# Eight-core post-LN transformer layer: how the V projection begins (half blocks first, later x blocks queued as V moves on, V bias first, fourteen V slots in K's buffers)

**Profile.** How to read it: one execution, slowest core, us unless ns; L and a number is a source line. 1 busy time by engine, 2 the same in 40 slices (tenths; PEclk the granted TensorE clock), 3 DMA queues, 4 the chain that set the end, 5 groups by cost and what they waited for, 6 DMA issues and landing times.

```text
span 3698.8 us, 47687 instructions; the slowest of 8 cores (3677.1 to 3698.8 us)
## 1 busy us (share of the span) xinstructions
PE 3404.4 (92%) x16016; PEld 1551.7 (42%) x16016; DVE 1609.6 (44%) x2350; ACT 1046.3 (28%) x1416; POOL 245.0 (7%) x410
## 2 busy tenths in 40 slices
PE   3999999999998556999999899999999999899997
PEld 1443444444444222444444344444444444344443
DVE  1305777777775362333333433323233333533314
ACT  0042666776677321111111111102111111111101
POOL 0000000000000130000000000000100000000000
PEclk8999999999999877999999999999999999999999
DMA  9272321221110875545544444574544444444563
GB/s 164 81 150 66 76 39 27 42 41 31 35 26 14 164 205 108 91 68 93 91 82 86 78 82 89 91 156 95 97 75 83 88 86 83 82 82 84 92 131 86
DMA packets 207132, 318.34 MB, mean 86 GB/s; under 512 B 96019, under 2 KB 141204, under 8 KB 203444
## 3 DMA queue, kind: packets, MB, share of 16 engines
q0 software_dynamic: 56880, 210.56, 32.3%
q1 hardware_dynamic: 150020, 104.73, 12.2%
HBM read 465.77 MB, written 50.79 MB: 140 GB/s over the span
## 4 chain that ended last, share of the span: by engine, by line
PE 84%; DVE 6%; DMA 5%; issue 3%; ACT 1%; SPq 1%; DVEq 0%; ACTq 0%; POOLq 0%
PE ps L490 40%; PE ps L519 12%; PE ps L431 7%; PE ps L414 7%; PE ps L572 6%; PE ps L448 5%; PE ps L386 4%; PE ps L368 2%; DVE Mparts L789 1%; DMA x_scr<-x2t 1%; ACT PT L640 1%; DMA V_scr<-Vstag 1%; DVE masked L783 1%; DMA id_bf<-ident 1%; SPq L1161 1%
## 5 line engine op out<-in xcount | busy, mean ns | idle before, releaser
L490 PE MATMUL ps<-Tm,Rw 128*128 128x512 bf16 x3072 | 687.3, 380 | 7.2 <-DVE Rw L881 7.2
L640 ACT ACTIVATE PT<-ps 128x1024 bf16<-128x1024 f32 (+1 forms) x720 | 574.3, 816 | 246.7 <-PE ps L431 211.0
L789 DVE TENSOR_REDUCE Mparts<-ps 128x1 f32<-128x1024 f32 x384 | 457.5, 1221 | 115.6 <-PE ps L414 113.4
L519 PE MATMUL ps<-Tm,Rw 128*128 128x512 bf16 x2048 | 446.1, 381 | 25.7 <-DMA Tm<-x2fm_scr 22.1
L490 PE MATMUL ps<-bbuf,Rw 128*128 128x512 bf16 x2048 | 457.3, 382 | 12.4 <-DVE tmps L926 12.4
L490 PEld LDWEIGHTS ps<-Tm,Rw 128*128 128x128 bf16 x3072 | 301.4, 98 | 372.6 <-issue 12.7
L490 PE MATMUL ps<-abuf,Rw 128*128 128x512 bf16 x2048 | 453.1, 379 | 1.0 <-DVE tmps L926 1.0
L431 PE MATMUL ps<-Qh,Kh 84*128 84x512 bf16 (+3 forms) x1344 | 374.7, 346 | 32.2 <-ACT PT L640 24.9
L414 PE MATMUL ps<-Kh,Qh 84*128 84x512 bf16 (+1 forms) x1152 | 341.8, 374 | 46.4 <-DVE Mparts L783 23.6
L448 PE MATMUL ps<-PT,Vh 128*65 128x512 bf16 (+3 forms) x1344 | 354.1, 347 | 0.9 <-ACT PT L640 0.7
L519 PEld LDWEIGHTS ps<-Tm,Rw 128*128 128x128 bf16 x2048 | 200.5, 98 | 270.9 <-issue 32.9
(11 more groups left out here) (102 smaller groups left out, 2115.8 us busy)
## 6 DMA issues: line engine op xcount, KB each, us to landing
Rw<-h1q POOLq DMA_DIRECT2D x128, 512.0 KB, 7.4
Rw<-h2q POOLq DMA_DIRECT2D x128, 512.0 KB, 7.7
Rw<-w12q POOLq DMA_DIRECT2D x64, 512.0 KB, 5.2
Rw<-w3q POOLq DMA_DIRECT2D x32, 512.0 KB, 6.1
V_scr<-Vstag SPq DMA_DIRECT2D x64, 130.0 KB, 1.8
Vh<-V_scr SPq DMA_DIRECT2D x16, 520.0 KB
x_fm<-xq POOLq DMA_DIRECT2D x8, 1024.0 KB, 46.4
K_scr<-Kstag SPq DMA_DIRECT2D x16, 512.0 KB, 5.8
```

The costliest lines, as they stand in the source:

```text
L490: mm = e.matmul(bank(dst), Rw[:, w, k, :], rhs(k), start=(fresh and k == 0), stop=(k == 15), skip_group_check=not fresh)
L519: mm = e.matmul(bank(4 * (i % 2) + 2 * w + ts), Rw[:, slot, 8 * w + c, :], T4[:, 8 * ts + c, :], start=(c == 0), stop=(c == 7))
L640: e.activation(PT[ci % NPT][:, 0:w], psum[0:128, r0:r0 + w], ACT.Exp).then_inc(pt_ok, 1)
L789: e.reduce_max(Mparts[:, qt, part:part + 1], bank(b0, n=w), axis=AX.X).then_inc(p1_red, 1)
```

**Timings so far.**

| | before |
|---|---|
| median of 3 runs | 3715.94 us |
| the profiled execution's own time | 3700.31 us |
| its span (slowest core, core 5) | 3698.8 us |
| spans of the eight cores | 3677.1 to 3698.8 us |
| PE busy | 3404.4 us (92%) |
| PE share of the chain that ended last | 84% |
| granted TensorE clock, mean of core 5 | 0.965 |

**Task.**

```
# x is [4, 4096, 1024], H = 16 heads of D = 64
qkv = x @ W_attn + b_attn                 # W_attn [1024, 3072]
q, k, v = split(qkv)                      # reshaped to heads
att = q k^T / sqrt(D) / temperature + alibi bias, causal
y = softmax(att) @ v
x = layernorm(x + y @ W_proj + b_proj)
h = silu(x w1^T * s) * (x w2^T * s)       # 4096 hidden, ternary weights
h = gelu(h h1^T * s); h = gelu(h h2^T * s)
x = layernorm(x + h w3^T * s)
```

**Modification.** The first x block and the first half of Wv are loaded in two halves along the contraction, and the first four units are done in two passes over them. Wv's second half comes third, and x blocks 3 to 7 are queued only when unit 8(t-2) is computed. The bias is the first DMA on SyncE's queue; the scale and the head rows are moved in between the V stores. Vstag becomes fourteen slots that lie in the two Kstag buffers, and the first K eviction waits for all V stores.

```diff
@@ -210,7 +210,7 @@
     Wkq_sb = [sb(A, f"Wkq_sb{i}", [128, 2, 8, 128], BF16) for i in range(3)]
     Kstag = [sb(A, f"Kstag{i}", [128, T], BF16) for i in range(2)]
     Qstag = [sb(A, f"Qstag{i}", [128, NT], BF16) for i in range(2)]
-    Vstag = [sb(A, f"Vstag{i}", [128, 8, 65], BF16) for i in range(4)]
+    Vstag = [Kstag[s // 7][:, 520 * (s % 7):520 * (s % 7) + 520] for s in range(14)]
     bv_bc = sb(A, "bv_bc", [128, C], F32)
     A.close()
     Cs = contextlib.ExitStack()
@@ -272,7 +272,9 @@
     v_ev = sem("v_ev")
     k_st = [sem(f"k_st{i}") for i in range(2)]
     q_st = [sem(f"q_st{i}") for i in range(2)]
-    v_st = [sem(f"v_st{i}") for i in range(4)]
+    v_st = [sem(f"v_st{i}") for i in range(14)]
+    xh_in = [sem(f"xh_in{i}") for i in range(2)]
+    wh_in = [sem(f"wh_in{i}") for i in range(2)]
     mask_in = sem("mask_in")
     other_in = sem("other_in")
     head_in = [sem(f"head_in{i}") for i in range(NSLOT)]
@@ -357,13 +359,22 @@
         e.wait_ge(stage_end, 5 * k)
 
     def pe(e):
-        for u in range(64):
+        for ch in range(2):
+            e.wait_ge(xh_in[ch], 16)
+            e.wait_ge(wh_in[ch], 16)
+            for u in range(4):
+                for c in range(4 * ch, 4 * ch + 4):
+                    mm = e.matmul(bank(4 + u), x_fm[:, 0, c, 128 * u:128 * u + 128],
+                                  Wv_sb[:, 0, c, :], start=(c == 0), stop=(c == 7))
+                if ch == 1:
+                    mm.then_inc(v_mm, 1)
+        for u in range(4, 64):
             t, nh, jt = u // 8, u // 4 % 2, u % 4
-            if jt == 0:
+            if jt == 0 and t > 0:
                 e.wait_ge(x_in[t], 16)
-                e.wait_ge(wv_in[nh], 16)
-            if u >= 4:
-                e.wait_ge(v_ev, u - 3)
+            if u == 4:
+                e.wait_ge(wv_in[1], 16)
+            e.wait_ge(v_ev, u - 3)
             for c in range(8):
                 mm = e.matmul(bank(4 + u % 4), x_fm[:, t, c, 128 * jt:128 * jt + 128],
                               Wv_sb[:, nh, c, :], start=(c == 0), stop=(c == 7))
@@ -610,6 +621,9 @@
 
         def kq_evicted(g):
             kind, oc, j = KQ[g]
+            if g == 0:
+                for s in range(14):
+                    e.wait_ge(v_st[s], 16 * (4 + (s < 8)))
             if j == 0 and oc >= 2:
                 e.wait_ge((k_st if kind == "K" else q_st)[oc % 2], 32 * (oc // 2))
             if g == 8:
@@ -731,29 +745,35 @@
 
     def dve(e):
         n = Tally()
-        e.wait_ge(const_in, 80)
-        e.tensor_scalar_mul(tstat[0:1, 1:2], tstat[0:1, 0:1], 8.0).then_inc(dv, 1)
-        e.wait_ge(dv, n.up())
-        e.reciprocal(tstat[0:1, 2:3], tstat[0:1, 1:2]).then_inc(dv, 1)
-        e.wait_ge(dv, n.up())
-        e.memset(srow_t[:], 1.0).then_inc(dv, 1)
-        e.wait_ge(dv, n.up())
-        e.tensor_scalar_mul(srow_t[:], srow_t[:], tstat[0:1, 2:3]).then_inc(srow_ok, 1)
-        e.wait_ge(sbc_in, 16)
-        e.tensor_scalar_mul(bq_s[:], bq_f[:], sbc[:, 0:1]).then_inc(bqs_ok, 1)
-        for i in range(4):
-            e.memset(Vstag[i][:, :, 64:65], 1.0).then_inc(dv, 1)
+
+        def scale_row():
+            e.wait_ge(const_in, 80)
+            e.tensor_scalar_mul(tstat[0:1, 1:2], tstat[0:1, 0:1], 8.0).then_inc(dv, 1)
+            e.wait_ge(dv, n.up())
+            e.reciprocal(tstat[0:1, 2:3], tstat[0:1, 1:2]).then_inc(dv, 1)
+            e.wait_ge(dv, n.up())
+            e.memset(srow_t[:], 1.0).then_inc(dv, 1)
+            e.wait_ge(dv, n.up())
+            e.tensor_scalar_mul(srow_t[:], srow_t[:], tstat[0:1, 2:3]).then_inc(srow_ok, 1)
+
+        for s in range(14):
+            e.memset(Vstag[s].rearrange("p (h c) -> p h c", c=65)[:, :, 64:65], 1.0
+                     ).then_inc(dv, 1)
             n.up()
         e.wait_ge(dv, n.n)
         e.wait_ge(bv_in, 16)
         for u in range(64):
-            nh = u // 4 % 2
-            if u >= 4:
-                e.wait_ge(v_st[u % 4], 16 * (u // 4))
+            s, nh = u % 14, u // 4 % 2
+            if u >= 14:
+                e.wait_ge(v_st[s], 16 * (u // 14))
             e.wait_ge(v_mm, u + 1)
-            e.tensor_tensor(Vstag[u % 4][:, :, 0:64],
+            e.tensor_tensor(Vstag[s].rearrange("p (h c) -> p h c", c=65)[:, :, 0:64],
                             bank(4 + u % 4).rearrange("p (h c) -> p h c", c=64),
                             bv_bc[:, 512 * nh:512 * nh + 512], ALU.add).then_inc(v_ev, 1)
+            if u == 16:
+                scale_row()
+        e.wait_ge(sbc_in, 16)
+        e.tensor_scalar_mul(bq_s[:], bq_f[:], sbc[:, 0:1]).then_inc(bqs_ok, 1)
 
         e.memset(Mparts[:], NEG).then_inc(dv, 1)
         e.wait_ge(dv, n.up())
@@ -1011,10 +1031,14 @@
             inverse_root(BANKS3[7], 8 * p + 7)
 
     def pool(e):
-        for t in range(2):
-            e.dma_start(out=x_fm[:, t], in_=xq[t]).then_inc(x_in[t], 16)
-            e.dma_start(out=Wv_sb[:, t], in_=wv[t]).then_inc(wv_in[t], 16)
-        for t in range(2, 8):
+        for ch in range(2):
+            cs = slice(4 * ch, 4 * ch + 4)
+            e.dma_start(out=x_fm[:, 0, cs, :], in_=xq[0, :, cs, :]).then_inc(xh_in[ch], 16)
+            e.dma_start(out=Wv_sb[:, 0, cs, :], in_=wv[0, :, cs, :]).then_inc(wh_in[ch], 16)
+        e.dma_start(out=Wv_sb[:, 1], in_=wv[1]).then_inc(wv_in[1], 16)
+        for t in range(1, 8):
+            if t >= 3:
+                e.wait_ge(v_mm, 8 * (t - 2))
             e.dma_start(out=x_fm[:, t], in_=xq[t]).then_inc(x_in[t], 16)
         for oc in range(8):
             if oc >= 3:
@@ -1108,27 +1132,30 @@
                     load_w12(1, w - 3)
 
     def sp(e):
+        e.dma_start(out=bv_bc[:],
+                    in_=b_attn[None, 2 * C:3 * C].broadcast_to([128, C])).then_inc(bv_in, 16)
         e.dma_start(out=scales[:], in_=scales_in[:]).then_inc(const_in, 16)
         e.dma_start(out=tstat[0:1, 0:1], in_=temp[None, :]).then_inc(const_in, 16)
         e.dma_start(out=bq_f[:], in_=bqk_in[:, 0, :]).then_inc(const_in, 16)
         e.dma_start(out=bk_sb[:], in_=bqk_in[:, 1, :]).then_inc(const_in, 16)
         e.dma_start(out=id_bf[:], in_=ident[:]).then_inc(const_in, 16)
-        e.dma_start(out=bv_bc[:],
-                    in_=b_attn[None, 2 * C:3 * C].broadcast_to([128, C])).then_inc(bv_in, 16)
-        e.wait_ge(srow_ok, 1)
-        e.dma_start(out=s_scr[:], in_=srow_t[:]).then_inc(srow_st, 16)
-        e.wait_ge(srow_st, 16)
-        e.dma_start(out=sbc[:], in_=s_scr[:]
-                    .rearrange("a (p b) -> (a p) b", p=128)).then_inc(sbc_in, 16)
-        for h in range(NSLOT):
-            e.dma_start(out=Kh[h][68:84, :], in_=k_other[:]).then_inc(other_in, 16)
-            e.dma_start(out=Qh[h][68:84, :], in_=q_other[:]).then_inc(other_in, 16)
         for u in range(64):
             t, nh, jt = u // 8, u // 4 % 2, u % 4
             r = 512 * t + 128 * jt
             e.wait_ge(v_ev, u + 1)
             e.dma_start(out=V_scr[r:r + 128, 520 * nh:520 * nh + 520],
-                        in_=Vstag[u % 4].rearrange("p h c -> p (h c)")).then_inc(v_st[u % 4], 16)
+                        in_=Vstag[u % 14]).then_inc(v_st[u % 14], 16)
+            if u == 24:
+                e.wait_ge(srow_ok, 1)
+                e.dma_start(out=s_scr[:], in_=srow_t[:]).then_inc(srow_st, 16)
+            if u == 32:
+                e.wait_ge(srow_st, 16)
+                e.dma_start(out=sbc[:], in_=s_scr[:]
+                            .rearrange("a (p b) -> (a p) b", p=128)).then_inc(sbc_in, 16)
+            if u in (36, 40, 44, 48):
+                h = (u - 36) // 4
+                e.dma_start(out=Kh[h][68:84, :], in_=k_other[:]).then_inc(other_in, 16)
+                e.dma_start(out=Qh[h][68:84, :], in_=q_other[:]).then_inc(other_in, 16)
 
         def kq_store(oc):
             for kind, stag, scr, st in (("K", Kstag, K_scr, k_st), ("Q", Qstag, Q_scr, q_st)):
@@ -1168,8 +1195,8 @@
                         in_=recs_sb[:, J, :]).then_inc(rec_st, 16)
             e.wait_ge(rec_st, 16 * (J + 1))
 
-        for i in range(4):
-            e.wait_ge(v_st[i], 16 * 16)
+        for s in range(14):
+            e.wait_ge(v_st[s], 16 * (4 + (s < 8)))
         for h in range(NSLOT):
             load_v(h)
         for oc in range(KQ_FIRST // 12):
```

**After the run.** The edit saved 1.2% of the run time.

| | before | after |
|---|---|---|
| median of all runs | 3712.41 us (4 runs) | 3663.32 us (4 runs) |
| the profiled execution's own time | 3700.31 us | 3659.25 us |
| its span (slowest core) | 3698.8 us | 3657.6 us (core 2) |
| first K matmul, eight cores | 176.3 to 178.3 us | 130.8 to 133.8 us |
| PE busy | 3404.4 us (92%) | 3391.4 us (93%) |

The ratio is 0.988, 95% interval 0.9846 to 0.9914: 1.2%, or about 45 us of 3712.

A forecast was written before the change was run, and what follows sets the result against it. Where the change acts, transfers and not TensorE were taken to bound the kernel. V was to end at 134 us, 43 us earlier: 3716 less 43, less a few us for the profiled execution, gave 3670 us, range 3648 to 3692.

The forecast's parts named there:

- The bound: V stage: transfers, not TensorE, bound it; 67 us are lost to waits and low clock, all on the path.
- four PSUM banks cover K's first eviction: Start of K: its first eviction may wait some us for the last V store, which four PSUM banks cover.
- The step on the slots: V stores: fourteen slots give a store 24 us to land, more than the waits seen before, 17.8 us at the longest.
- the DMA engines are no longer full: During V: a later 1 MB x block comes once per 13.8 us beside 76 to 84 GB/s of stores, leaving engines unfilled.
- Theory E: Forecast for x blocks queued in halves: DMA engines serve two queues packet by packet in turn; V ends at 139 to 146 us.
- The bias and the scale: Start of V: the 0.5 MB bias lands at 10 to 15 us, and no constant or scale is waited for.
- The first loads: Before unit 4 of V: 3 MB of x and Wv, with the bias, are in by about 28 us.
- The 3 us that it added for later stalls: V from 28 us: 480 matmuls take 103 us, plus 3 us for leftover stalls, so V ends at 134 us.
- The rival: Late-queued x blocks take 46.4 us, not 27; five lose 19 us each, 97 in all: 3770 us; no separate chance given.

**Why the prediction was right, and where its reasoning was not.**

The prediction was 3670 us, with 3648 to 3692 as its range; the median was 3663 us. It said that V, which ended at 176.8 us, would end at 134, 43 us sooner. It ended at 132.4 us in the mean of the cores, 44.9 us sooner, and the ratio of 0.988 on 3712 us is 45 us as well, with an interval from 32 to 57 us.

- **The main cause.** V stores had four slots and shared the DMA engines with 11.5 MB of loads queued at once, and while both queues had work the engines moved about as many packets of the one as of the other. In the kernel before, from 50 to 65 us, the two queues moved 288 packets (loads) and 289 (stores and small transfers). With all x blocks queued and fourteen slots they moved 311 and 313 in 15 us, in the mean 7.4 KB each for a load and 0.93 KB each for a store, which is 2.2 stores where V makes 8.7 units. Of the 44.9 us, 36.2 come from the slots and the pacing of the x blocks together: with four slots and all blocks queued V ended at 168.6 us. Fourteen slots store up the units that the queue cannot take; pacing ends the time in which it cannot. With four slots alone V ended 16.9 us later than with the change, with all blocks queued alone 20.0 us later, so they are worth about their sum and neither does the work of the other.
- **The bound.** The prediction said that transfers and not TensorE bound the stage, and that each us of V is a us of the kernel. Right: V ended 67 us later than its 110 us of matmuls need, K and Q came right behind, the first stretch of 576 K and Q matmuls took 124.32 us before and after (core 1), and K started 43 to 47 us sooner on every core. It said that four PSUM banks cover K's first eviction while that waits for the last V store. Right: on core 5 it waited until 135.2 us, 3 us into K, and PE did not stop.
- **The step on the slots compared the wrong numbers.** It said that fourteen slots give a store 24 us to land, more than the waits then seen, 17.8 us at the longest. The 17.8 us were a wait of PE for an eviction. The stores of the kernel before took longer to land: those issued from 35 to 50 us took 28.2 us in the median, and the longest 33.6 us (core 5). In the changed kernel the longest took 18.8 us on core 2 and 23.9 us on core 5, so no eviction waited, but with next to nothing to spare. The same argument would have called pacing needless, and without pacing stores issued from 35 to 50 us took 43.7 us and PE stopped. What counts is how many stores the queue moves until the loads are in, 8.7 by 80 us, plus the slots, against the 34 units that V wants to have made: 11 units short is 19 us, and 20.0 were measured.
- **The engines did stay full.** It said that with the x blocks paced the DMA engines are no longer full. On core 5 their share was 1.00 or more from 20 to 65 us, and 0.76 to 1.02 from there to 125 us. What changed is that the load queue was empty for part of the time: from 35 to 50 us it moved 222 packets, and the stores' queue 1370. That V had no stall in spite of full engines is in part luck.
- **One packet for one.** From 35 to 50 us on core 5 the two queues moved 311 and 313 packets with all blocks queued and fourteen slots, 322 and 325 with four slots, and 559 and 557 with each block in two halves. Theory E read this as the engines taking the queues in turn; the traces show the equal counts and not the order. Halving the load's packet, from 7.4 to 3.6 KB, raised the stores' share from 0.29 to 0.52 MB in 15 us and ended V 8.3 us sooner.
- **The bias and the scale.** It said that the bias would land at 10 to 15 us and that no constant would be waited for. The bias landed sooner, 6.0 us after its issue at about 1 us, and the first eviction waits for neither. With the old order of the bias, the scale and the head rows put back V ended 9.3 us later. That is the scale's price: the first eviction waited for it until 37.0 us on core 5, and the bias had landed at 21.4 us, so no run shows a gain from the bias being first.
- **The first loads.** It said that Wv's second half, 3 MB into the queue, is in by about 28 us and that V runs from there. It was in at 28.1 us on core 5. Its own figures give less: 3 MB and the 0.5 MB bias at 127 GB/s up to 20 us and 179 GB/s behind are in by about 26 us, so 28 is a good guess and not the sum. The 3 us that it added for later stalls were not needed on core 5, where 480 matmuls ran in 103.8 us without a gap. With the first block and weights loaded whole V ended 1.3 us later: the halves let PE start at 14 to 16 us instead of 20 to 22.5, but it runs out of work before Wv's second half is in, and on four of eight cores it then goes on at a granted clock of 0.76. The prediction gave the halves no time of their own.
- **The rival.** It put the slower side at 3770 us, if an x block queued late still took 46.4 us to land. It took 13.3 us in the median with the pacing, and 48.9 us in the run with all x blocks queued and fourteen slots (core 5): the 46.4 us were mostly queueing behind other blocks, as the prediction held likelier.

**What to carry to other kernels.**

Where two DMA queues both have work, compare their packets before their bytes: here they moved 311 and 313 packets in 15 us, so the queue with the small ones (0.93 KB against 7.4 KB) got 0.29 MB against 2.29 MB, and its rate until the other was empty set the stall. Buffers then helped by their number times the work of one, and queueing the loads only as they are needed helped by ending the contest; each was worth 17 to 20 us of a 45 us gain. The earlier start was worth little, 1.3 us, because the next load ended later than the work that it brought forward.

**What the runs showed of the hardware.**

- Whole 1 MB x blocks moved in packets of 7.4 KB in the mean, and the same blocks in two halves along the contraction in packets of 3.6 KB, at nearly the same total rate beside full store traffic, 173 and 172 GB/s. I had not expected the way a load is cut to move the share of another queue.
- In the changed kernel PE waited 1.6 to 3.1 us for Wv's second half on the eight cores. From 28 to 35 us the granted clock was then 0.76 on cores 1, 2, 3 and 7 (waits of 2.4 to 3.1 us) and 1.00 on cores 0, 4, 5 and 6 (waits of 1.6 to 3.0 us). With the first block and weights whole PE did not pause there, and cores 0, 1, 6 and 7 all had 1.00 from 28 to 35 us. So the clock was lower behind such a pause on four cores and not on the other four; why is open. 0.76 is a mean over the stretch: us by us core 7 had 0.71 from 28 to 29 us, 0.50 from 29 to 31, 0.58 from 31 to 32, and 1.00 from 32 to 35.
